# A graph network on one core: one gather of the edge stage handed from GpSimd to SyncE, and SyncE's row copies put in front of a wait

**Profile.** The page is one execution under the profiler, slowest core; times in us unless marked ns, Lnnn a source line. Parts: engine busy times, 40 slices in busy tenths (PEclk is TensorE's granted clock), DMA queues, the critical chain, the costliest instruction groups (busy, mean ns, idle before and its releaser), DMA issues. The chain is left out here.

```text
span 1240.9 us, 26292 instructions
## 1 busy us (share of the span) xinstructions
PE 1013.7 (82%) x5213; PEld 643.4 (52%) x5213; DVE 953.0 (77%) x4294; ACT 690.4 (56%) x1522; POOL 931.3 (75%) x980
## 2 busy tenths in 40 slices
PE   5999999989999999999999604778778778777880
PEld 2555555548878777877777502333334333333330
DVE  3544444446999999999999972788888887888894
ACT  2555445432678787878787772344444444544552
POOL 6777777777777777777777767777777777777777
PEclk9999999989999999999999857899898998999995
DMA  7888888543567676767667544444444433343430
GB/s 175 233 228 228 225 225 229 133 145 108 166 206 233 207 227 207 228 208 229 214 219 218 179 153 107 123 119 123 131 125 118 130 122 110 121 122 108 132 109 30
DMA packets 173276, 206.41 MB, mean 166 GB/s; under 512 B 103879, under 2 KB 118280, under 8 KB 173205
## 3 DMA queue, kind: packets, MB, share of 16 engines
q1 hardware_dynamic: 139233, 159.18, 41.1%
q0 software_dynamic: 31232, 45.98, 15.0%
q10 hardware_dynamic: 2740, 0.60, 0.3%
HBM read 101.24 MB, written 77.56 MB: 144 GB/s over the span
## 5 line engine op out<-in xcount | busy, mean ns | idle before, releaser
L457 POOL DMA_INDIRECT out<-rows,put_at x196 | 190.6, 972 | 59.7 <-issue 39.0
L435 POOL DMA_INDIRECT rows<-agg_d,dst_at x194 | 184.1, 949 | 66.6 <-issue 53.2
L419 POOL DMA_INDIRECT agg_d<-rows,put_at x196 | 188.1, 960 | 59.8 <-issue 52.8
L410 POOL DMA_INDIRECT rows<-in_x,src_i x196 | 185.2, 945 | 62.5 <-issue 59.1
L450 POOL DMA_INDIRECT node_work<-agg_d,src_i x194 | 183.1, 944 | 59.2 <-issue 56.7
L700 ACT ACTIVATE node_work<-node_work,nshift,nscale 128x96 f32<-128x96 f32 x392 | 145.6, 453 | 87.1 <-DVE nshift L956 87.0
L468 PE MATMUL ps<-ident,x_in 128*96 128x128 f32 x588 | 84.3, 281 | 103.7 <-DMA ea<-in_edge_attr 100.6
L833 DVE SCALAR_TENSOR_TENSOR ps<-hidden,ps 96x512 f32<-96x512 f32 x49 | 33.9, 692 | 124.5 <-ACT hidden L679 124.5
L745 ACT ACTIVATE nT<-ps 96x512 f32<-96x512 f32 x99 | 56.7, 592 | 123.5 <-PE ps L468 120.8
L468 PEld LDWEIGHTS ps<-ident,x_in 128*96 128x96 f32 x588 | 65.6, 131 | 110.3 <-issue 106.6
L735 ACT ACTIVATE rows<-yc,cshift,cscale 128x96 f32 (+1 forms) x196 | 75.5, 456 | 79.3 <-DVE cshift L1076 79.1
(11 more groups left out here) (149 smaller groups left out, 2197.6 us busy)
## 6 DMA issues: line engine op xcount, KB each, us to landing
agg_d<-zeros SPq DMA_DIRECT2D x40, 480.0 KB
x_in<-in_x SPq DMA_DIRECT2D x49, 384.0 KB
node_work<-agg_d SPq DMA_DIRECT2D x49, 384.0 KB
agg_d<-node_work SPq DMA_DIRECT2D x49, 384.0 KB
out<-node_work SPq DMA_DIRECT2D x49, 384.0 KB
mask<-cont_d SPq DMA_DIRECT2D x49, 208.0 KB
ein<-rows SPq DMA_DIRECT2D x49, 192.0 KB
mask<-cont_d SPq DMA_DIRECT2D x49, 192.0 KB, 3.3
```

What stands on the lines that cost most here:

```text
L410: pool.indirect_dma_start(rows[:, g * EJ + j, :], None, x, rows_at(src_i, g, j)).then_inc(xs_gathered[g % 2][j], 16)
L419: pool.indirect_dma_start(agg_d, rows_at(put_at, g, j), rows[:, g * EJ + j, :], None).then_inc(agg_added[g % 2][j], 16)
L435: pool.indirect_dma_start(rows[:, g * EJ + j, :], None, x1_d, rows_at(dst_at, g, j)).then_inc(xd_gathered[g % 2][j], 16)
L457: pool.indirect_dma_start(out, rows_at(put_at, g, j), rows[:, g * EJ + j, :], None, bounds_check=N - 1, oob_is_err=False).then_inc(out_sca ...
```

**Starting point.**

- median of three runs: 1242.59 us
- profiled execution, its own time: 1242.75 us
- its span: 1240.9 us
- TensorE busy: 1013.7 us (82%)
- VectorE busy: 953.0 us (77%)
- ScalarE busy: 690.4 us (56%)
- GpSimd busy: 931.3 us (75%), 980 instructions
- mean DMA rate: 166 GB/s

**Reference program.**

```python
# x [50000, 96]; src, dst [25000] (dst sorted); edge_attr_32, edge_attr_96
# layer 0
edge_input = concatenate([x[src], edge_attr_32])
messages   = gelu(edge_input @ mW1 + mb1) @ mW2 + mb2
gates      = sigmoid(gelu(edge_input @ gW1 + gb1) @ gW2 + gb2)
aggregated = segment_sum(messages * gates, dst)
update     = gelu(concatenate([x, aggregated]) @ uW1 + ub1) @ uW2 + ub2
x1 = layernorm(x + (layernorm(x + update) * ln_g + ln_b))
# layer 1
K, Q, V = x1[src] @ Wk + bk, x1[dst] @ Wq + bq, x1[src] @ Wv + bv   # 8 heads of 12
E_      = edge_attr_96 @ We + be
score   = exp(clip((K * Q / sqrt(12) * E_).sum(per head), -5, 5))
h       = segment_sum(V * score, dst) / (segment_sum(score, dst) + 1e-6)
out     = layernorm(x1 + h)
```

**Patch.** In the edge stage SyncE reads the 40 src indices of tile 195 into a row of SBUF, and waits for them before its first load. In each of its 40 steps that clear the sum tensor it also loads one index into a register and copies that row of x into a small tensor in HBM. After the 40 steps it loads that tensor into the tile's rows, and the last group's load waits for this. GpSimd leaves out that tile's gather. VectorE fills the tile with zeros at the start.

In the attention stage the eight row copies of a step stand in front of the wait for the scan instead of behind the mask's load, and the loads of their indices carry no run-time bounds check.

```diff
+            sp.dma_start(tail_x[:, :], src[TFULL * P:E].rearrange("(a p) -> a p", a=1)).then_inc(tail_x_loaded, 16)
+            sp.wait_ge(tail_x_loaded, 16)
+
             def edge_step(i, q, inner, zeroing=False):
...
-                    for j in range(EJ):
+                    last = isinstance(i, int) and i + 2 == EFULL
+                    if last:
+                        sp.wait_ge(tail_x_placed, 16)
+                    for j in range(EJ - 1 if last else EJ):
                         sp.wait_ge(xs_gathered[s][j], per_slot(i + 2, s))
...
                 if zeroing:
                     sp.dma_start(agg_d[bass.DynSlice(i * P * ZJ + 2 * P * ZJ, P * ZJ), :].rearrange("(p j) f -> p (j f)", j=ZJ), zeros[:]).then_inc(zeros_stored, 16)
+                    node = sp.value_load(tail_x[0:1, bass.DynSlice(i + 2, 1)], min_val=0, max_val=N - 1)
+                    sp.dma_start(tail_d[bass.DynSlice(i + 2, 1), :], x[bass.DynSlice(node, 1), :]).then_inc(tail_x_fetched, 16)
 
             sweep(sp, -2, ZSTEPS - 2, 4, 0, lambda i, q, inner: edge_step(i, q, inner, True), XSLOTS)
+            sp.wait_ge(tail_x_fetched, 16 * TTAIL)
+            sp.dma_start(rows[0:TTAIL, TFULL, :], tail_d).then_inc(tail_x_placed, 16)
             sweep(sp, ZSTEPS - 2, EGROUPS - 1, 0, 2, edge_step, XSLOTS)
...
+                k = g * TSTEP
+                if k < TAIL:
+                    _, nodes = nc.values_load_multi_w_load_instructions(tail_list[0:1, k:k + TSTEP], engines=[mybir.EngineType.SP], min_val=0, max_val=N - 1,
+                                                                     skip_runtime_bounds_check_because="src and dst hold rows of x")
+                    for n, node in enumerate(nodes):
+                        tail_row(k + n, node)
                 sp.wait_ge(cont_stored, 48)
                 if g >= 2:
                     sp.wait_ge(cscanned, g - 1)
                 sp.dma_start(mask[:, s, :], cont_d[:, g * EROWS:(g + 1) * EROWS].broadcast_to([DH, EROWS])).then_inc(cmask_loaded[s], 16)
-                k = g * TSTEP
-                if k < TAIL:
-                    _, nodes = nc.values_load_multi_w_load_instructions(tail_list[0:1, k:k + TSTEP], engines=[mybir.EngineType.SP], min_val=0, max_val=N - 1)
-                    for n, node in enumerate(nodes):
-                        tail_row(k + n, node)
...
-                for j in range(EJ):
+                for j in range(EJ - 1 if g == EFULL else EJ):
                     if g == 0:
                         pool.wait_ge(group_loaded[j], 16)
                     if g >= 2:
...
+            dve.memset(rows[:, TFULL, :], 0.0).then_inc(pads_set, 1)
```

More of the change, by code:

```diff
@@ L57 @@
 ACT = mybir.ActivationFunctionType
+assert TTAIL == ZSTEPS
 assert EGROUPS == NGROUPS and 2 * TQ < TFULL < ETILES and ETAIL_P
@@ L97, in build @@
         x1_d = agg_d[0:N, :]
+        tail_d = nc.dram_tensor("tail_d", [TTAIL, D], F32).ap()
         cont_d = nc.dram_tensor("cont_d", [1, EGROUPS * EROWS + EJ], F32).ap()
@@ L128, in build @@
         tail_rows = sb("tail_rows", [P, 2, D])
+        tail_x = sb("tail_x", [1, TTAIL], I32)
         x_in = sb("x_in", [P, XSLOTS, NJ * D])
@@ L232, in build @@
         lnb_placed = sem("lnb_placed")
+        tail_x_loaded, tail_x_fetched, tail_x_placed = sem("tail_x_loaded"), sem("tail_x_fetched"), sem("tail_x_placed")
         tail_loaded, tail_set, tail_gathered = sem("tail_loaded"), sem("tail_set"), sem("tail_gathered")
@@ L270, in _ @@
             sp.dma_start(next_r[:, 0, :], dst[1:TQ * P + 1].rearrange("(q p) -> q p", p=P)).then_inc(index_loaded, 16)
-            sp.wait_ge(pads_set, 3)
+            sp.wait_ge(pads_set, 4)
             tile_load(src_r, src, 0, src_loaded)
@@ L652, in _ @@
                 act.dma_start(to[:], row(of).broadcast_to([P, D])).then_inc(weights_loaded, 16)
-            act.wait_ge(pads_set, 6)
+            act.wait_ge(pads_set, 7)
             act.dma_start(Wvs[:, 0:D], Wv).then_inc(weights_loaded, 16)
@@ L808, in _ @@
             dve.tensor_scalar(need[:], pairs[:], 16, None, ALU.mult).then_inc(needs_made, 1)
-            dve.wait_ge(pads_set, 6)
+            dve.wait_ge(pads_set, 7)
             dve.wait_ge(edge_weights_loaded, EDGE_WEIGHTS)
```

**Forecast.** The prediction took GpSimd's gathers and scatters, issued one behind the other, to set the end. The 1.25 us saved was given back waiting for stores of x1, SyncE's additions cost nothing, sum 0 us: 1242.5 us, 1240.3 to 1245.2 in 8 of 10.

**After the run.** Run time stayed within half a per cent, down by 0.16%.

The kernel after takes 1242.59 us in the median of 33 runs (1240.68 to 1244.76), the kernel before, measured beside it, 1244.21 us in 34 runs (1240.32 to 1250.01). The ratio is 0.9984 with a 95% interval of 0.9977 to 0.9992: about 2 us faster. The lowest times are alike; what is gone are the high ones, above 1245 us (11 of the 34 runs before, none of the 33 after).

What follows compares the result with a forecast made beforehand.

Steps and rivals of the forecast that it cites:

- the 0.3% that was called the same: Whole kernel: a time within 0.3% of the kernel before, chance 0.84; faster 0.08, slower 0.08.
- GpSimd sets the end: Whole kernel: GpSimd issues all gathers and scatters one behind the other, 1.25 us each, 0.972 plus 0.30 in the last stage.
- The gather that GpSimd saves in the edge stage is given back at the stores of x1: At 720 to 740 us: GpSimd comes 1.25 us sooner and waits 1.25 us longer, sum 0 us.
- The stores of x1 don't move: Update stage, begun on TensorE at 272.86 us: stores stay, as TensorE's 5.03 us a step, not the gathers, paces the edge stage.
- SyncE's 40 fetches cost nothing: Edge stage: one wait, 40 index loads and 40 small issues priced at nothing, since SyncE waits there for gathers.
- The attention stage has 7 us in hand: Attention stage: ScalarE's last rows written by 1227.4 us, GpSimd's last four scatters start at 1234.38; feeding TensorE sooner isn't the end.

**Why the prediction was right.**

The forecast was 1242.5 us with no change as the likeliest case; measured were 1242.59 us and a ratio of 0.9984, inside the 0.3% that was called the same. The class was right, but one of its steps missed, and that the time came out to 0.1 us is luck: the forecast started from 1242.59 us, the median of three runs of the kernel before, whose median in 34 runs is 1244.21, and a gain of 1.6 us that it didn't see made up for this.

- GpSimd sets the end, by indirect DMAs one behind the other. Right. Four gathers more, placed late, where it waits for nothing, took the kernel after from a ratio of 0.9984 to one of 1.0025 (not measured side by side), 5.1 us for the 5.0 that they take. In the traces they lengthen the way from the end of GpSimd's last wait for a store of x1 to the start of its last scatter from 498.77 to 503.76 us.
- The gather that GpSimd saves in the edge stage is given back at the stores of x1. Right. GpSimd was 1.27 us sooner at 247 us and waited 1.45 us longer at 721 us (3.49 for 2.04). With the edge stage's part of the change alone the ratio was 1.0013 (0.9995 to 1.0032). Of the waits for these stores the prediction read two, 3.6 us in sum over the usual 0.30; there was a third, of 1.89 us at 727.47, and the sum is 5.2. It differs between executions (0.55 to 7.0 us in ten profiles), but in all ten GpSimd waits for the last of these stores (0.85 to 2.21 us), and a GpSimd that comes sooner there gains nothing.
- The stores of x1 don't move. Right as to the change, but they move by themselves: the last store wait ended at 736.46, 736.73, 736.81, 737.92, 738.52, 738.85, 739.05, 739.19, 739.41 and 740.05 us in ten profiles. The mean of the four with 195 gathers in the edge stage is 738.1, that of the six with 196 is 738.4. The end moves with it: the last scatter starts 498.73 to 498.87 us later in seven of the ten; the other three have the late gathers or a wait at the ring that is told below.
- SyncE's 40 fetches cost nothing. Right within the measurement, with less room than the word says. They take 0.61 to 0.68 us each to issue, and the update stage still begins at 272.90 us (272.86 before). SyncE's waits between 15 and 225 us shrink from 86.5 to 20.2 us, so most of its room in those steps is used. The whole change gave a ratio of 0.9984 where the attention stage's part alone gave 0.9976, and the edge stage's part alone gave 1.0013 where no change is 1: some 0.1% slower each time, which the intervals don't tell from nothing.
- The attention stage has 7 us in hand, so feeding TensorE sooner is worth nothing. This step failed, and the main cause of the measured 2 us lies behind it. The 7 us were read at the last scatters, one of two places where GpSimd meets that stage. The other is the ring of 24 groups that the gathers by src fill: the last two gathers may start only when SyncE has loaded group 24 out of its place. In the profile before, that load was issued at 981.86 us and GpSimd arrived at 986.72, 2.4 us in hand after the load's 2.5 us, and no row of waiting showed it. In other executions it is late: with the edge stage's part of the change alone, where the attention stage is as before, the gather waited 1.82 us there, and with one small store more in each of SyncE's 42 row-copying steps 4.43 us. After the change the same load is issued at 946.00 us, 36 us sooner.
- The main cause of the outcome is that SyncE no longer holds GpSimd up at this ring. With only SyncE's row copies moved in front of the wait for the scan, and their index loads unchecked, the kernel took 1241.33 us, ratio 0.9976 (0.9964 to 0.9988), and its highest run was 1243.11 us, for 1249.5 before. With only the ring wait of the last two gathers taken away, and SyncE's work as it was, it took 1242.36 us, ratio 0.9982 (0.9966 to 0.9998). Moving the copies with their checks kept (0.9976) or leaving out the checks in the old place (0.9981) is enough by itself. The upper runs that stay without the ring wait, to 1245.33 us, have a cause that is still open.

The Trainium skill, page "DMA: Bandwidth & Descriptors", section "Anatomy of one DMA — SWDGE (gpsimd) path", gives a transfer about 2.0 us fixed and its bytes at 436 GB/s. An estimate from that page for the ring's load of 192 KB is 2.0 + 0.45 = 2.45 us. The page measured DMAs issued from GpSimd, and this one is SyncE's. The traces agree all the same: 2.43 and 2.55 us from the load's issue to the start of the gather that waits for it.

**What to carry to other kernels.**

When an engine runs through the whole kernel without a gap, list every wait in its program, also those that the profile shows at zero, and work out for each how early its releaser was: the smallest of these, not the last one, is the room that the releasing stage has. A buffer ring has such a wait. Here its tightest place was at the end of GpSimd's pass, as GpSimd fills a group in 5.0 us and SyncE empties one in 9.5. Where the room is as small as what the times vary by from one execution to the next (here 2.4 us in hand, and a last store that ends its wait up to 3.6 us sooner or later), one profile doesn't show the cost: compare the spread of many runs, and look whether the high ones go.

**What the runs showed of the hardware beyond that.**

- Eight index loads into SyncE's registers took 3.03 to 3.44 us with run-time bounds checks (median 3.08 of 42 steps before), and 0.98 to 1.37 us (median 1.01) with nothing but the checks left out: 0.26 us saved on each.
- TensorE's granted clock in the attention stage stood at 1.00, its full 2.4 GHz, in each stretch from 770 to 1130 us after the change, and between 0.86 and 0.94 before in stretches of 60 us, where TensorE stood idle for SyncE's loads (46.4 us in 27 waits for ea, the edge attributes, between 770 and 1160 us; after, there is no such wait in that stretch). Two rows of the two kernels for 830 to 890 us, with start and end, length, and for TensorE, its loads, VectorE, ScalarE and GpSimd the busy time and instructions, then the granted clock, the DMA share and GB/s:

```profile
830.00:890.00 60.00, 47.46 (x162) 22.89 (x160) 48.48 (x215) 27.81 (x58) 45.36 (x49) 0.86 0.48 127
```

```profile
830.00:890.00 60.00, 48.72 (x194) 23.20 (x193) 56.63 (x257) 32.16 (x67) 45.37 (x49) 1.00 0.53 141
```

After the change TensorE runs 32 instructions more in the same 60 us, at a busy time that is only 1.26 us longer.
- The profile can name a wrong releaser: the ring wait of 4.43 us was put down to ScalarE, which that instruction doesn't wait for.
